# Attention and feed-forward block: key tiles worked in groups of two, with one block of side products per group

### What does this kernel compute?

```python
# attention
q = einsum('bsd,hpd->bhsp', x, q_w) + q_b          # x is the layer-normed input here
k = einsum('bsd,hpd->bhsp', x, k_w) + k_b
v = einsum('bsd,hpd->bhsp', x, v_w) + v_b
scores = einsum('bhqp,bhkp->bhqk', q, k) / sqrt(64)
attn = softmax(scores, axis=2)                     # over the queries, for each key
ctx = einsum('bhqk,bhkp->bqhp', attn, v)
out = concat(ctx) @ l_w.T + l_b
# feed forward, with x_prev the tokens shifted by one
xr = mu_r * x + (1 - mu_r) * x_prev;  xk = mu_k * x + (1 - mu_k) * x_prev
out = sigmoid(xr @ W_r.T) * (square(relu(xk @ W_k.T)) @ W_v.T)
# the whole
x = x + layernorm(attention(layernorm(x)))
x = x + layernorm(feed_forward(layernorm(x)))
```

### What was edited?

Two key tiles make a group, and a slot has four. TensorE's order in a group is: scores of tile 2g+2, the context products of tiles 2g and 2g+1 back to back, scores of tile 2g+3, then one block of side work; there are four such blocks in a slot, where there were eight shares. The ring of exponentials holds four key tiles instead of two, and so do `v_scaled` and `e_inv`. For room, `qk_f` has one buffer instead of two, the second half of k one instead of two, `v_out` is half as wide, and `c_in` is gone: the stored context is loaded into the tile `c_lo` and split in place. The output projection, which was in three parts over three key tiles, is one block of 24 products behind the third of the q and k projections; the projections of q and k and the token tile of the next batch move ahead (the latter by a slot), and the other engines' queues are put in the matching order. The first tiles and the last slots are arranged anew for the same reason. No product, exponential or subtraction of the computation is added or dropped.

```diff
+    E_KEYS = 4
...
-        e_ring = sb("e_ring", [P, 4, S])
...
+        k_parts = "hi lo x_hi x_lo".split()
+        k_first = {m: sb(f"k_{m}_first", [P, 2, HALF], F32R) for m in k_parts}
+        k_last = {m: sb(f"k_{m}_last", [P, HALF], F32R) for m in k_parts}
+        e_ring = sb("e_ring", [P, 2 * E_KEYS, S])
+        qk_f = sb("qk_f", [P, HALF])
         v_pair = sb("v_pair", [P, 2, KT, P])
-        v_scaled = sb("v_scaled", [P, 2, P])
-        v_out = sb("v_out", [P, HP])
...
+            def load_context(n, stored, at, odd=0):
+                sp.wait_ge(att_done, at)
                 sp.sem_inc(sp_passed, 1)
                 sp.wait_ge(c_out_dma, stored)
                 sp.sem_inc(sp_passed, 1)
...
-            def split_context(n, last=False, odd=0):
+            def split_context(n, odd=0):
                 c_hi, c_lo = context_parts(odd)
                 pool.wait_ge(c_hi_done, n + 1)
                 pool.sem_inc(pool_passed, 1)
-                pool.wait_ge(att_done, n if last else n + 1)
-                pool.sem_inc(pool_passed, 1)
-                low(c_lo, c_in[:, :, :], c_hi).then_inc(c_lo_done, 1)
+                low(c_lo, c_lo.bitcast(F32), c_hi).then_inc(c_lo_done, 1)
...
             def slot(s):
...
+                n, o, f, j = s.i - 8, s.i - 9, s.i - 10, s.i + 1
+                if s.qk:
+                    split_w(s.i + 1)
+                if s.fin:
+                    power_ff(f)
+                if s.pre:
+                    power_in(j)
+                scale_v(s.i, s.par, 2)
+                scale_v(s.i, s.par, 3)
+                if s.qk:
+                    split_qk(s.i + 1, 1 - s.par, 0)
+                    split_qk(s.i + 1, 1 - s.par, 1)
+                if s.post:
                     split_context(n)
+
+                scale_v(s.i, s.par, 4)
+                if s.ffn:
+                    split_mix(o)
+                scale_v(s.i, s.par, 5)
+                if s.qk:
+                    split_qk(s.i + 1, 1 - s.par, 2)
+
+                if s.post:
+                    power_att(n)
+                scale_v(s.i, s.par, 6)
+                if s.post:
+                    power_x1(n)
+                scale_v(s.i, s.par, 7)
+
+                if s.ffn:
+                    split_ka(o)
+                if s.more:
+                    scale_v(s.i + 1, 1 - s.par, 0)
+                    scale_v(s.i + 1, 1 - s.par, 1)
+                if s.qk:
+                    split_qk(s.i + 1, 1 - s.par, 3)
...
             def full_qk(n, pair, u):
                 act.wait_ge(qk_done, qk_at(n, u))
-                act.wait_ge(lo_done, lo_at(n, u - 2))
+                act.wait_ge(lo_done, lo_at(n, u - 1))
                 act.sem_inc(act_passed, 1)
-                act.activation(qk_f[:, u % 2, :], side[1][:, :], ACT.Identity,
+                act.activation(qk_f[:, :], AT_QK[u], ACT.Identity,
                                bias=qk_bias[:, BIAS_ROW[u], bass.ds(pair, 1)],
                                scale=Dh ** -0.5 if QK[u][0] == "q" else 1.0).then_inc(f_done, 1)
...
                     act.wait_ge(context_done, i * 8 + (kt + 1))
-                    act.activation(e_ring[:, (2 * kt + h) % 4, :], score[h][:, :], ACT.Exp,
+                    act.activation(e_ring[:, (2 * kt + h) % (2 * E_KEYS), :], score[h][:, :], ACT.Exp,
...
             def slot(s):
...
+                o, f, j = s.i - 9, s.i - 10, s.i + 1
+                if s.qk:
+                    high_w(s.i + 1)
+                if s.ffn:
+                    keep_y(o, s.p, AT_Y, s.fin)
+                exps_ahead(s, 2)
+                exps_ahead(s, 3)
+                split_next(s, 0)
+
+                exps_ahead(s, 4)
+                split_next(s, 1)
+                if s.fin:
+                    store_out(f)
+                exps_ahead(s, 5)
+                split_next(s, 2)
+
+                exps_ahead(s, 6)
+                if s.pre:
+                    keep_xt(j, ((j + 8) // 8) % 2, j % 8)
+                exps_ahead(s, 7)
+                if s.ffn:
+                    ff_relu(o, AT_K)
+                    ff_gate(o, AT_R)
+
+                exps_ahead(s, 8)
                 keep_context(s.i)
                 store_context(s.i, s.b, s.p)
...
             def slot(s):
...
+                n, o, f, j = s.i - 8, s.i - 9, s.i - 10, s.i + 1
+                maxima_ahead(s, 2)
+                if s.fin:
+                    tail_product(f, AT_V, True)
+                if s.pre:
+                    in_moments(j)
+                inverse_ahead(s, 2)
+                maxima_ahead(s, 3)
+                if s.fin:
+                    tail_out(f, s.par)
+                if s.pre:
+                    in_norm(j)
+                if s.post:
+                    post_high_context(n)
+                inverse_ahead(s, 3)
+
+                maxima_ahead(s, 4)
+                if s.ffn:
+                    post_mix(o)
+                inverse_ahead(s, 4)
+                maxima_ahead(s, 5)
+                if s.pre:
+                    in_split(j, s.post)
+                inverse_ahead(s, 5)
+
+                maxima_ahead(s, 6)
+                if s.post:
+                    post_attention(n, AT_OUT)
+                inverse_ahead(s, 6)
+                maxima_ahead(s, 7)
+                if s.post:
+                    post_residual(n, s.par, x1[:, s.par, :])
+                inverse_ahead(s, 7)
+
+                maxima_ahead(s, 8)
+                if s.pre:
+                    in_v(j, 0)
+                if s.post:
+                    post_y(n, s.par)
+                if s.ffn:
+                    tail_square(o)
+                inverse_ahead(s, 8)
+                maxima_ahead(s, 9)
+                if s.ffn:
+                    tail_gate(o)
+                if s.pre:
+                    in_v(j, 1)
+                inverse_ahead(s, 9)
...
             def weighted(i, kt):
                 if kt == 0:
                     pe.wait_ge(c_out_done, i + 1)
+                    pe.wait_ge(f_done, f_at(i, 3))
                 pe.wait_ge(v_scaled_done, i * 8 + (kt + 9))
                 for c in range(2):
                     for h in range(2):
-                        mm = pe.matmul(context[head_rows(h), halves(c)], v_scaled[:, kt % 2, head_rows(h)],
-                                       e_ring[:, (2 * kt + h) % 4, halves(c)], start=kt == 0, stop=kt == KT - 1)
+                        mm = pe.matmul(context[head_rows(h), halves(c)], v_scaled[:, kt % E_KEYS, head_rows(h)],
+                                       e_ring[:, (2 * kt + h) % (2 * E_KEYS), halves(c)], start=kt == 0,
+                                       stop=kt == KT - 1)
...
+            def project_out(n, bank, odd=0):
                 c_hi, c_lo = context_parts(odd)
-                if part == 0:
-                    take(SIDE0, (post_step, post_at(n, "bias")))
-                    pe.wait_ge(c_lo_done, n + 2)
-                mm = split_product(side[0][:, 0:D],
-                                   [(c_hi[:, g, :], c_lo[:, g, :], wl_hi[:, g, :], wl_lo[:, g, :])
-                                    for g in range(*OUT_PARTS[part])], first=part == 0, last=part == 2)
-                if part == 2:
-                    mm.then_inc(att_done, 1)
+                pe.wait_ge(c_lo_done, n + 2)
+                split_product(bank, [(c_hi[:, g, :], c_lo[:, g, :], wl_hi[:, g, :], wl_lo[:, g, :])
+                                     for g in range(PAIRS)]).then_inc(att_done, 1)
...
+            def first_side(s):
+                if s.qk:
+                    pe.wait_ge(f_done, f_at(s.i, 2))
+                    if s.pre_before:
+                        pe.wait_ge(in_step, in_at(s.i, "v1"))
+                    project_qk(s.i + 1, 0)
+                    if s.ffn:
+                        pe.wait_ge(y_step, y_at(s.i - 9, 2))
+                    if s.fin:
+                        pe.wait_ge(tail_step, tail_at(s.i - 10, "product"))
+                    project_qk(s.i + 1, 1)
+
+            def second_side(s):
+                if s.qk:
+                    pe.wait_ge(f_done, f_at(s.i + 1, 1))
+                else:
+                    pe.wait_ge(tail_step, tail_at(s.i - 10, "product"))
+                if s.pre:
+                    transpose_xn(s.i + 1)
+                if s.qk:
+                    project_qk(s.i + 1, 2)
+                if s.post:
+                    project_out(s.i - 8, AT_OUT)
+
+            def third_side(s):
+                if s.ffn:
+                    if s.pre:
+                        pe.wait_ge(in_step, in_at(s.i + 1, "low"))
+                    pe.wait_ge(post_step, post_at(s.i - 8, "bias"))
+                    feed_k(s.i - 9, AT_K)
+                    feed_r(s.i - 9, AT_R)
+                if s.pre:
+                    pe.wait_ge(f_done, f_at(s.i + 1, 2))
+                    project_v(s.i + 1, 0)
+
+            def fourth_side(s):
+                if s.pre:
+                    project_v(s.i + 1, 1)
+                if s.qk:
```

(169 more changed lines are left out.)

394 lines of the change are left out of this document (143 added, 251 removed).

### What did one profiled run look like?

One profiled execution on the slowest core, in us unless ns is written; L12 is line 12 of the kernel. 1 busy time (PEld: TensorE's weight loads), 2 busy tenths in 40 slices (PEclk: granted clock), 3 DMA queues, 4 the chain that ended last, 5 costly groups with the idle time before them and its releaser, 6 DMA issues.

```text
span 2931.9 us, 57373 instructions
## 1 busy us (share of the span) xinstructions
PE 2833.7 (97%) x15872; PEld 1639.2 (56%) x15872; DVE 2132.2 (73%) x3444; ACT 1766.3 (60%) x3142; POOL 1088.0 (37%) x1534
## 2 busy tenths in 40 slices
PE   7999999999999999999999999999999999999966
PEld 5444455555555555555555555555555555555555
DVE  5565567777777777777777777777777777677767
ACT  3666666666666666666666666666666666666631
POOL 1222233343343343343343343343343343344334
PEclk9999999999999999999999999999999999999987
DMA  5223242332332332332332332332332332222211
GB/s 153 84 78 84 77 110 72 98 96 71 98 96 71 96 97 71 96 97 71 96 98 71 96 90 78 95 98 71 86 106 71 94 98 77 74 77 81 65 56 41
DMA packets 273512, 251.76 MB, mean 86 GB/s; under 512 B 35248, under 2 KB 223792, under 8 KB 273200
## 3 DMA queue, kind: packets, MB, share of 16 engines
q1 hardware_dynamic: 197680, 209.14, 25.5%
q10 hardware_dynamic: 75776, 41.95, 4.8%
HBM read 108.41 MB, written 75.50 MB: 63 GB/s over the span
## 4 chain that ended last, share of the span: by engine, by line
PE 49%; DVE 27%; issue 16%; ACT 3%; POOL 1%; ACTq 1%; DVEq 1%; DMA 1%; SPq 0%; POOLq 0%
PE side L925 18%; PE context L976 17%; PE score L966 13%; DVE neg_max L741 10%; DVE mix L775 4%; ACT e_ring L576 3%; DVE stats L704 3%; DVE mix L780 2%; DVE gate L796 1%; DVE c_hi L695 1%; DVE x L765 1%; POOL v_scaled L441 1%; DVE att L757 1%; PE context L925 1%; DVE att L710 1%
## 5 line engine op out<-in xcount | busy, mean ns | idle before, releaser
L576 ACT ACTIVATE e_ring<-score,neg_max 128x1024 f32<-128x1024 f32 x1024 | 1133.8, 1112 | 769.8 <-DVE neg_max L741 766.7
L741 DVE TENSOR_REDUCE neg_max<-score 128x1 f32<-128x1024 f32 x1024 | 1203.8, 1217 | 267.3 <-PE score L966 267.3
L976 PE MATMUL context<-e_ring,v_scaled 128*64 128x512 f32 x4096 | 992.1, 605 | 24.4 <-POOL v_scaled L441 21.8
L441 POOL TENSOR_TENSOR v_scaled<-v_pair,e_inv 128x128 f32<-128x128 f32 x512 | 207.9, 406 | 1178.2 <-DVE e_inv L746 1145.3
L976 PEld LDWEIGHTS context<-e_ring,v_scaled 128*64 128x64 f32 x4096 | 248.5, 136 | 510.1 <-issue 428.3
L966 PE MATMUL score<-q_hi,k_hi 64*128 64x512 f32 x1024 | 457.6, 447 | 5.6 <-ACT e_ring L576 3.3
L966 PE MATMUL score<-q_hi,kx_hi 64*128 64x512 f32 x1024 | 457.8, 447 | 1.9
L966 PE MATMUL score<-q_lo,k_hi 64*128 64x512 f32 x1024 | 400.4, 391 | 0.0
L966 PE MATMUL score<-q_lo,kx_hi 64*128 64x512 f32 x1024 | 400.3, 391 | 0.0
L966 PE MATMUL score<-q_hi,k_lo 64*128 64x512 f32 x1024 | 399.5, 390 | 0.0
L966 PE MATMUL score<-q_hi,kx_lo 64*128 64x512 f32 x1024 | 399.4, 390 | 0.0
(11 more groups left out here) (158 smaller groups left out, 4864.9 us busy)
## 6 DMA issues: line engine op xcount, KB each, us to landing
kx_hi<-k_hi SPq DMA_DIRECT2D x256, 128.0 KB, 2.3
kx_lo<-k_lo SPq DMA_DIRECT2D x256, 128.0 KB, 2.4
v_pair<-v_scr SPq DMA_DIRECT2D x64, 512.0 KB, 4.0
c_scr<-c_out ACTq DMA_DIRECT2D x64, 512.0 KB, 3.2
c_in<-c_scr SPq DMA_DIRECT2D x64, 512.0 KB, 3.6
v_scr<-v_out SPq DMA_DIRECT2D x60, 512.0 KB, 3.2
w_raw<-in_wqk SPq DMA_DIRECT2D x128, 128.0 KB, 2.6
x_n<-in_x SPq DMA_DIRECT2D x64, 128.0 KB, 2.7
```

What stands on the lines that cost most here:

```text
L441: pool.tensor_tensor(v_scaled[:, kt % 2, :].rearrange("p (h c) -> p h c", h=2), v_pair[:, s.par, kt, :].rearrange("p (h c) -> p h c", h=2) ...
L576: act.activation(e_ring[:, (2 * kt + h) % 4, :], score[h][:, :], ACT.Exp, bias=neg_max[:, kt % 2, h:h + 1], accum_out=e_sum[:, kt % 2, h:h ...
L741: dve.reduce_max(neg_max[:, kt % 2, h:h + 1], score[h][:, :], AX.X, negate=True).then_inc(max_done, 1)
L976: mm = pe.matmul(context[head_rows(h), halves(c)], v_scaled[:, kt % 2, head_rows(h)], e_ring[:, (2 * kt + h) % 4, halves(c)], start=kt == ...
```

### What were the times without the change?

| what | value |
|---|---|
| median of 3 runs | 2932.48 us (2930.97 to 2933.05) |
| the profiled execution | 2933.67 us, its span 2931.9 us |
| busy share of the span | PE 97%, DVE 73%, ACT 60%, POOL 37% |
| 1130 to 1480 us (8 slots) | PE busy 348.01 of 350.00 us, DVE 265.01, ACT 217.74, POOL 134.43 |
| 80 to 400 us (first batch) | PE busy 317.42 of 320.00 us |
| 2530 to 2880 us (end of the last batch) | PE busy 310.68 of 350.00 us |
| 2880 to 2932 us (after it) | PE busy 29.89 of 52.00 us |
| L741 DVE row maxima, one head | 1217 ns |
| L562 ACT bias and scale of a q or k half | 688 ns |
| L569 ACT its rounding to the high part | 631 ns |
| chain that ended last | PE side L925 18%, PE context L976 17%, PE score L966 13%, DVE neg_max L741 10%, issue 16% |

### What did the forecast say?

TensorE was taken to bound the kernel where the change acts, busy 348 of 350 us in the middle. 2932 - 90 - 16 + 75 - 12 = 2889 us, 8 times in 10 between 2842 and 2932 us.

### What happened to the run time?

New time over old: 1.0173, so slower.

The changed kernel takes 2983.53 us (median of 4 runs, 2981.31 to 2984.81) against 2932.77 us before: a ratio of 1.0173, 95% interval 1.0156 to 1.0191. It is 51 us slower; 2889 us was predicted, with a range of 2842 to 2932 us.

What follows compares the result with a forecast made beforehand.

Steps and rivals of the forecast that it cites:

- 12 us more gain in the last batch: Last batch, said not to be bound by TensorE alone: should gain another 12 us.
- The other cost: Second group: TensorE waits for GpSimd's context split before the output projection, 1.4 us a slot for 56 slots, about 75 us.
- Fewer block boundaries: TensorE, each two-tile group: one context boundary (0.15 us) and one side boundary (0.2 us) go; 64 slots save 90 us.
- waits for scaled values: In each slot: these waits, about 0.25 us a slot, go too, saving 16 us.
- The strongest way to the other side: Second group: VectorE's queue arrives late with the 3.9 us mix, the c_lo chain ends 1.5 us later still; time 2955 us.

Runs made afterwards that it cites:

- the five kernels edited at other places: Changed kernel with projection behind feed-forward 2956.74 us; last slots in old overlap 2923.68; context split ahead 2904.4; both latter 2845.33; old overlap plus two-part projection 2916.69.
- the mended kernel: Changed kernel with only the last slots put back to the overlap of before, output projection in one block at the end: 2923.68 us, ratio 0.9971.

### Why was the prediction wrong?

The forecast was 2889 us, 44 us faster; measured was 2983.5 us, 51 us slower.

**The main cause of the outcome** is the order of the last slots. The eight token tiles of the last batch go through output projection and feed-forward layer there with nothing to hide behind, and the new order ties the projection of tile n and the feed-forward of an earlier tile into one chain: 21.0 us a step instead of 11.5 us. The split of the next tile's context and its output projection stand ahead of this tile's feed-forward products, in GpSimd's queue and in TensorE's. The stretch behind the last slot's context store grew from 124.2 to 196.4 us. With only the last slots put back to the overlap of before the kernel took 2923.7 us, 60 us less than as changed and 9 us less than before the change. The prediction had no term for the new order of the last slots, though the diff shows TensorE's `last_slot` with the output projection ahead of the feed-forward products, and though the profile before shows the stretch as one where TensorE doesn't set the time (busy 29.89 of the last 52 us). That is the step that failed: the sum was made over 64 slots and taken for the whole kernel, and what lies behind them was put at nothing without a reason. Its only term near the end, 12 us more gain in the last batch, came from no row. The eight slots of that batch gained 7.7 us (332.5 to 324.8 us between context stores) against 3.4 us in a batch of the middle (351.9 to 348.5 us), so 4.3 us more, and behind them came a loss of 72 us.

**The other cost was foreseen, with its size.** The forecast said that TensorE would wait about 1.4 us a slot before the output projection, since GpSimd splits the context behind the first q half, which ScalarE takes up only after the exponentials of the group. In the trace the split ends 9.7 us after the group's first score (about 10 us in the forecast), TensorE could have gone on 8.4 us after it (8.6 us), and the wait is 1.30 us. With the split moved ahead of that q half the kernel took 2904.4 us, 79 us less than as changed, against 75 us in the sum. The mechanism, the place and the size of this term were right. It costs more than the order of the last slots, but since it was in the sum it doesn't explain the miss.

**The saving was right in the middle, and not in the first batch.** Fewer block boundaries, 1.4 us a slot, and no more waits for scaled values, 0.25 us, made 1.65 us a slot in the forecast. With the context split moved ahead, a slot in the middle falls from 44.0 to 42.17 us, 1.8 us. Two context blocks of 1.87 us became one of 3.58 us, a boundary of 0.16 us, where 0.15 us was estimated. The Trainium skill, TensorEngine Tiling (Array Packing), section Key Properties, says that a change of the tiling mode drains TensorE; the trace agrees, as far as it goes: between blocks of another form the start-to-start step is 0.32 us where it is 0.24 us inside a block. In the first batch a slot gained only 0.67 us (38.48 to 37.81 us), about what four context boundaries of 0.16 us come to: it has no output projection and no feed-forward work, and the kernel before put its side work behind five of the eight key tiles, so four blocks in the place of five save one side boundary and not four. The forecast counted four for all 64 slots. Over the 64 slots the forecast was -43 us, and measured between the context stores of slots 0 and 63 it is -33 us. The sum comes this close partly by luck: the first and the last batch gave about 7 us less each than their terms, and the six batches between gave 21 us where about 15 us were in the sum.

**The start was not counted either.** The first token tile of the next batch, the fourth q and k projection and a second score block now stand ahead of slot 0, and the context of slot 0 is stored 12.1 us later (9.6 to 10.9 us later in the traces of the five kernels edited at other places, whose start is the same). In the first 98 us TensorE waits 5.0 us for the bias step of that projection, where such waits came to 1.8 us before, and 4.1 us for the norm of the token tile, a wait that wasn't there. The granted clock of these 98 us is 0.86 as well, against 0.97 before (0.88 to 0.90 in the other five). That is read from the traces; no run took it apart.

**The strongest way to the other side named the wrong thing.** It said that VectorE, with 3.9 us of the mix in its queue, would bring the context split 1.5 us later still. The diff shows the mix of the second group behind the maxima of that group's first key tile, so it can't hold up the exponentials that the split waits for. The maxima of head 0 ended 2.25 us after the group's first score (2.4 us in the forecast), and the context was split on the schedule of the sum. The mix and its rounding also took only about 2.1 us, see below.

**What the runs excluded.** The bulk of the loss at the end is not from the loss of the tile `c_in`: with the in-place load kept, 58 of the 72 us came back. It is not the clock of itself: with only TensorE's output projection moved behind the feed-forward products, 27 us came back while the granted clock of that stretch was 0.61, no higher than the 0.63 of the changed kernel; with the whole order mended it rose to 0.70. Of the remaining 14 us behind the last slot, 7 us came back when the output projection was cut in two around the transpose; the last 6.6 us were not isolated, and the in-place load may have a part in them.

### What carries over to other kernels?

A change that saves a little in each turn of a loop has to pay for its prologue and its epilogue: write down the time from the last milestone of the loop to the end, and trace one step of the new epilogue by hand, engine queue by engine queue, as carefully as a turn of the loop. In an epilogue without cover, look for an operation of the next tile that has to wait and stands ahead of the chain of this one: here it made a step 21.0 us instead of 11.5 us. Placed in a gap, with its inputs ready, such an operation does no harm: with 15 of the 24 projection products of the next tile ahead of this tile's transpose, the mended kernel was 7 us faster than with all 24 behind. Count the boundaries that go away for each kind of turn, too: the first batch had fewer to lose. And when an operation is put behind another in an in-order queue, ask what that other waits for: here one position in GpSimd's queue was worth 79 us, more than the whole loss of 51 us.

### What did the runs show of the hardware?

In the changed kernel with its last slots mended, a norm on VectorE (128x256, SBUF to SBUF) took 2.43 us when it started 0.06 us after a subtraction on GpSimd of 2.34 us, and 0.41 us alone; it ended 0.15 us after GpSimd did. In the kernel before, a subtraction of two SBUF tiles on VectorE (the first step of the mix) had the same fate: 2.08 us in the median of 64, and 0.42 us in the changed kernel, where it no longer meets the context split. With the context split moved ahead in GpSimd's queue, and nothing altered on VectorE, it met it again and took 2.11 us. The Trainium skill, SBUF — State Buffer, section SBUF: two separate sides, tells of one port pair that VectorE and GpSimd share as an exclusive lock, held for the whole instruction; the traces agree, since VectorE isn't slowed in proportion but held to GpSimd's end: with 1.8 us of GpSimd's subtraction left it took 2.08 us, with 2.28 us left 2.43 us. The records don't show the moment of the release: both ended 0.28 and 0.15 us behind GpSimd, which is less than they take alone. That is 1.7 us of VectorE's time in each slot, off the critical path in the middle: with it back, and the context split early, a slot there took 42.17 us, against 43.57 us. In the mended last slots the slowed norm stood in the chain.

```profile
1520.34 2.39 POOL L407 TENSOR_TENSOR c_lo<-c_in,c_hi 128x1024 fp32r<-128x1024 f32 x1
1520.93 2.08 DVE L775 TENSOR_TENSOR mix<-y_t 128x256 f32<-128x256 f32 x1
```

TensorE's step in the last slots depends on what it did just before. In the changed kernel, after 11 us of idling, the first products of 256 columns followed one another at 0.21 us, and from 2853.38 us on at 0.12 us. The granted clock (the number before the last two) is 0.51 in the first stretch and 1.00 in the second, so these are the clock's two levels, 1.2 and 2.4 GHz:

```profile
2849.40:2853.38 3.98, 3.97 (x19) 3.97 (x19) 0.00 (x0) 0.00 (x0) 0.65 (x2) 0.51 0.00 0
2853.38:2856.30 2.92, 2.92 (x26) 2.72 (x24) 0.00 (x0) 0.00 (x0) 0.00 (x0) 1.00 0.00 0
```

The 18 feed-forward products took 2.06 us behind the 24 of the output projection. With the projection moved behind them they came first after a gap, and took 4.20 us at a granted clock of 0.50. In these last slots, a block that followed a long gap paid about twice for its products.
